# Attention and graph layer on one core: W's packets, mask and projection in another order

### What is the reference?

```python
# L0: x is 96 x 1024, all weights 1024 x 1024, mask[n, m] from the edge list
q, k, v = x @ wq.T + bq, x @ wk.T + bk, x @ wv.T + bv
q2, k2, v2 = (q @ wiq.T + biq), (k @ wik.T + bik), (v @ wiv.T + biv)     # split into 16 heads of 64
scores = jnp.einsum('hnd,hmd->hnm', q2, k2) * scale + mask[None]
attn = jax.nn.softmax(scores, axis=-1)
out = jnp.einsum('hnm,hmd->hnd', attn, v2)                               # heads joined: 96 x 1024
x = _layernorm(x + out @ wo.T + bo)
# L1
h = x @ W
al, ar = h @ a[0, :d], h @ a[0, d:]
e = jnp.exp(-leaky_relu(al[src] + ar[dst], 0.1))
h_prime = segment_sum(e[:, None] * h[dst], src) / (segment_sum(e, src)[:, None] + EPS)
x = _layernorm(x + elu(h_prime))
```

### What does the change do?

- Each of W's DMAs of 512 columns is cut into two of 256 columns, so a contiguous run is 1 KB instead of 2 KB; the semaphores count 128 instead of 64 for a unit.
- W's second unit is loaded behind tile 15 instead of behind tile 13. ScalarE adds up W's products later, the last of them behind the evacuations of the probabilities.
- The transposed edge count and the mask are made two tiles earlier on VectorE (behind tile 15), one tile earlier on TensorE. The probabilities are scaled one tile earlier for three of the four banks, one a tile.
- The first heads' probabilities are transposed behind wiv's second tile instead of its third, and mixed in the middle of the third instead of the fourth. VectorE evacuates the mixes behind tiles 23 and 25 instead of 24 and 26.
- The projection goes by tiles: both sums over the first mix for wo's tiles 0 and 1, then the second's, then tiles 2 and 3 each whole. Before, all four tiles took the first mix and then all four the second.

```diff
--- before.py
+++ after.py
@@ -66,7 +66,8 @@
     BANDED_OUT = (T_WQ, T_WK, T_WV, T_WO)
 
     W_UNITS = tuple(range(TILES, TILES + 4))
-    UNITS = (*range(13), W_UNITS[0], 13, W_UNITS[1], *range(14, 22), W_UNITS[2], 22, W_UNITS[3], *range(23, TILES))
+    UNITS = (*range(13), W_UNITS[0], 13, 14, 15, W_UNITS[1], *range(16, 22), W_UNITS[2], 22, W_UNITS[3],
+             *range(23, TILES))
 
     BANK_ORDER = (0, 2, 1, 3)
 
@@ -78,9 +79,9 @@
     SPREAD_AT = (12, 13)
     EDGES_AT = 12
 
-    SUMS_AT = {13: (0, 1), 14: (2,), 15: (3, 4), 16: (5,), 17: (6, 7)}
-
-    SCALES_AT = {21: (0,), 22: (2,), 23: (1, 3)}
+    SUMS_AT = {15: (0, 1), 16: (2,), 17: (3, 4), 18: (5,)}
+
+    SCALES_AT = {20: (0,), 21: (2,), 22: (1,), 23: (3,)}
 
     MASK_AT = (18, 19, 20, 21)
 
@@ -88,9 +89,9 @@
     X_ROWS = 56
     SP_MORE = {(3, 1): 2}
 
-    LOADS_AT = {0: (5,), 1: (6,), 2: (7,), 3: (8, 9), 4: (10,), 5: (11,), 6: (12,), 7: (W_UNITS[0], 13),
-                8: (W_UNITS[1],), 9: (14,), 10: (15,), 11: (16,), 12: (17,), 13: (18,), 14: (19, 20), 15: (21,),
-                16: (W_UNITS[2],), 17: (22, W_UNITS[3]), 18: (23,), 19: (24,)}
+    LOADS_AT = {0: (5,), 1: (6,), 2: (7,), 3: (8, 9), 4: (10,), 5: (11,), 6: (12,), 7: (W_UNITS[0],), 8: (13,), 9: (14,),
+                10: (15,), 11: (W_UNITS[1],), 12: (16, 17), 13: (18,), 14: (19, 20), 15: (21,), 16: (W_UNITS[2],),
+                17: (22, W_UNITS[3]), 18: (23,), 19: (24,)}
 
     EVEN_BANDS, ODD_BANDS = (0, 1), (2, 3)
 
@@ -326,9 +327,11 @@
 
             gw = gat_w.rearrange("(a k b) n -> a b k n", a=4, k=KC)
             ks = slice(KC // 2 * (g // 2), KC // 2 * (g // 2) + KC // 2)
-            cols = slice(HALF * (g % 2), HALF * (g % 2) + HALF)
-            for a in bands:
-                queue.dma_start(w_cols[32 * a:32 * a + 32, ks, cols], gw[a, :, ks, cols]).then_inc(gat_w_in[g], 16)
+            for q in range(2 * (g % 2), 2 * (g % 2) + 2):
+                cols = slice(TR * q, TR * q + TR)
+                for a in bands:
+                    queue.dma_start(w_cols[32 * a:32 * a + 32, ks, cols], gw[a, :, ks, cols]
+                                    ).then_inc(gat_w_in[g], 16)
 
         def load(queue, unit, bands):
 
@@ -453,13 +456,13 @@
                                             ).then_inc(wa_prod_ready, 1)
 
             for g in range(2):
-                pool.wait_ge(gat_w_in[g], 64)
+                pool.wait_ge(gat_w_in[g], 128)
             products(range(0, KC))
             link(nc.gpsimd.tensor_tensor(wsum[:, :], w_cols[:, 0, 0:3 * P], w_cols[:, 1, 0:3 * P], ALU.add))
             for k in range(2, KC // 2):
                 link(nc.gpsimd.tensor_tensor(wsum[:, :], wsum[:, :], w_cols[:, k, 0:3 * P], ALU.add))
             for g in range(2, 4):
-                pool.wait_ge(gat_w_in[g], 64)
+                pool.wait_ge(gat_w_in[g], 128)
             products(range(KC, POOL_TURNS))
             for k in range(KC // 2, KC):
                 ins = nc.gpsimd.tensor_tensor(wsum[:, :], wsum[:, :], w_cols[:, k, 0:3 * P], ALU.add)
@@ -576,18 +579,19 @@
                 if tile == 18:
                     exps(0)
             exps(2)
+            exps(1)
             load(act, T_WO + 1, ODD_BANDS)
-            exps(1)
+            exps(3)
+            evacuate_v2(0)
+            evacuate_probsT((0, 2))
             load(act, T_WO + 2, ODD_BANDS)
-            exps(3)
+            add_up((6, 7))
             load(act, T_WO + 3, ODD_BANDS)
-            evacuate_v2(0)
-            add_up((8, 9, 10))
-            evacuate_probsT((0, 2))
-            add_up((11, 12))
+            add_up((8,))
+            evacuate_probsT((1, 3))
+            add_up((9,))
             evacuate_v2(1)
-            evacuate_probsT((1, 3))
-            add_up((13,))
+            add_up((10, 11, 12, 13))
             act.wait_ge(mean_psum, 1)
             nc.scalar.activation(mean_rows[:, :], misc[1][:, 0:N], ACT.Copy).then_inc(mean_rows_ready, 1)
             act.wait_ge(rstd_ready, 1)
@@ -732,7 +736,7 @@
 
                 dve.wait_ge(gat_a_spread, 2)
                 for g in range(4):
-                    dve.wait_ge(gat_w_in[g], 64)
+                    dve.wait_ge(gat_w_in[g], 128)
                 for i, k in enumerate(ks):
                     if i:
                         dve.wait_ge(wa_dve_ready, i)
@@ -792,7 +796,7 @@
                     soften_weights()
                 if tile == EDGES_AT + 2:
                     read_edges()
-                if tile == EDGES_AT + 5:
+                if tile == EDGES_AT + 3:
                     read_count()
                     build_mask()
                 if tile == MASK_AT[0]:
@@ -801,9 +805,9 @@
                     mask_scores(BANK_ORDER[MASK_AT.index(tile)])
                 for b in SCALES_AT.get(tile, ()):
                     scale_probs(b)
-                if tile == 24:
+                if tile == 23:
                     evacuate_oT(0)
-                if tile == 26:
+                if tile == 25:
                     evacuate_oT(1)
             products_with_a((6, 7))
             residual_1(0)
@@ -976,7 +980,7 @@
                                                 dst_pair[:, c, :, :].rearrange("p s n -> p (s n)"), start=False,
                                                 stop=(c == EC - 1))
                     last.then_inc(edges_psum, 1)
-                if tile == EDGES_AT + 2:
+                if tile == EDGES_AT + 1:
                     pe.wait_ge(count_copied, 1)
                     pe.wait_ge(gat_a_cols_ready, 1)
                     nc.tensor.transpose(wide[1][0:N, 0:N], count[:, :], ident[0:N, 0:N]).then_inc(countT_psum, 1)
@@ -1037,23 +1041,27 @@
                                                    probs[:, hh, :], ident[0:N, 0:N])
                     last.then_inc(probsT_psum, 1)
 
-            for tile in (T_WIV, T_WIV + 1, T_WIV + 2):
+            for tile in (T_WIV, T_WIV + 1):
                 row_products(tile, 0)
                 row_products(tile, 1)
             transpose_probs((0, 2))
-            row_products(T_WIV + 3, 0)
+            row_products(T_WIV + 2, 0)
             pe.wait_ge(probsT_ready, 2)
             mix_heads(0)
+            row_products(T_WIV + 2, 1)
+            row_products(T_WIV + 3, 0)
+            transpose_probs((1, 3))
             row_products(T_WIV + 3, 1)
-            transpose_probs((1, 3))
             pe.wait_ge(oT_ready, 1)
             pe.wait_ge(probsT_ready, 4)
             project(0, 0, (0, 1))
             mix_heads(1)
-            for t in range(1, TPM):
+            project(1, 0, (0, 1))
+            pe.wait_ge(oT_ready, 2)
+            project(0, 1, (0, 1))
+            project(1, 1, (0, 1))
+            for t in (2, 3):
                 project(t, 0, (0, 1))
-            pe.wait_ge(oT_ready, 2)
-            for t in range(TPM):
                 project(t, 1, (0, 1))
 
             def graph_products(part, ks):
@@ -1093,7 +1101,7 @@
                 last.then_inc(agg_psum, 1)
 
             for g in range(4):
-                pe.wait_ge(gat_w_in[g], 64)
+                pe.wait_ge(gat_w_in[g], 128)
             pe.wait_ge(yT_ready, 4)
             pe.wait_ge(wa_ready, POOL_TURNS)
             pe.wait_ge(wa_dve_ready, 2 * KC - POOL_TURNS)
```

### Where does the old version spend its time?

The page is one execution under the profiler, slowest core; times in us unless marked ns, Lnnn a source line. Parts: engine busy times, 40 slices in busy tenths (PEclk is TensorE's granted clock), DMA queues, the critical chain, the costliest instruction groups (busy, mean ns, idle before and its releaser), DMA issues.

```text
span 143.7 us, 3921 instructions
## 1 busy us (share of the span) xinstructions
PE 126.5 (88%) x1598; PEld 112.6 (78%) x1598; DVE 104.6 (73%) x207; ACT 54.1 (38%) x158; POOL 74.7 (52%) x76
## 2 busy tenths in 40 slices
PE   5969989899999999979999979997769999999920
PEld 5858989697999999978999867674658998877810
DVE  0366648579999995577899999949988635755462
ACT  3101211487644322053492494656680000163210
POOL 6997699999000075499969400099995000100010
PEclk9999999999999999999999999999999999999995
DMA  2899999999999999999999999999940000000003
GB/s 111 241 298 326 338 291 345 329 346 349 349 347 337 317 316 320 338 351 347 347 349 346 326 315 327 324 347 351 347 159 7 5 0 5 0 0 0 0 0 109
DMA packets 34250, 34.71 MB, mean 241 GB/s; under 512 B 3104, under 2 KB 31976, under 8 KB 34232
## 3 DMA queue, kind: packets, MB, share of 16 engines
q1 hardware_dynamic: 17110, 17.54, 40.0%
q10 hardware_dynamic: 16578, 16.82, 38.3%
q0 software_dynamic: 544, 0.12, 0.5%
HBM read 34.06 MB, written 0.39 MB: 240 GB/s over the span
## 4 chain that ended last, share of the span: by engine, by line
PE 34%; DMA 33%; issue 13%; DVE 6%; POOL 5%; ACT 3%; ACTq 3%; POOLq 0%; DVEq 0%
PE acc L919 22%; DMA raw<-in_L_gnn_wik 10%; DMA raw<-in_L_gnn_wk 9%; DMA gat_w_sb<-in_L_gnn_W 9%; PE misc L1024 6%; DMA raw<-in_L_gnn_wq 5%; DVE wt L646 4%; POOL wa_prod L452 3%; ACTq L322 2%; POOL scratch L452 1%; PE acc L1063 1%; PE wide L933 1%; PE acc L1007 1%; PE misc L991 1%; DVE small L715 1%
## 5 line engine op out<-in xcount | busy, mean ns | idle before, releaser
L646 DVE STREAM_TRANSPOSE wt<-raw 128x1024 f32<-128x1024 f32 x56 | 66.9, 1225 | 18.1 <-DMA raw<-in_L_gnn_wq 6.5
L919 PE MATMUL acc<-xT,wt 128*64 128x96 f32 (+1 forms) x576 | 40.4, 258 | 3.1 <-DVE wt L646 2.9
L919 PEld LDWEIGHTS acc<-xT,wt 128*64 128x64 f32 (+1 forms) x576 | 38.1, 155 | 6.0 <-DVE wt L646 2.3
L452 POOL TENSOR_TENSOR wa_prod<-gat_w_sb,gat_a_all 128x1024 f32<-128x1024 f32 x10 | 21.6, 2185 | 4.8 <-DVE gat_a_all L782 3.6
L933 PE MATMUL wide<-wt,vT 128*96 128x256 f32 x64 | 14.7, 383 | 2.0 <-DVE wt L646 1.1
L473 POOL TENSOR_TENSOR small<-small 96x1 f32<-96x1 f32 x2 | 1.1, 567 | 28.8 <-DVE small L719 28.8
L452 POOL TENSOR_TENSOR scratch<-gat_w_sb,gat_a_all 128x1024 f32<-128x1024 f32 x4 | 8.8, 2192 | 12.4 <-DMA gat_w_sb<-in_L_gnn_W 12.4
L933 PEld LDWEIGHTS wide<-wt,vT 128*96 128x96 f32 x64 | 10.1, 163 | 5.9 <-DVE wt L646 1.7
L919 PE MATMUL acc<-kT,wt 128*64 128x96 f32 (+1 forms) x192 | 13.2, 257 | 1.2 <-DVE wt L646 1.2
L919 PEld LDWEIGHTS acc<-kT,wt 128*64 128x64 f32 (+1 forms) x192 | 12.7, 155 | 1.5 <-ACT k2T L510 1.0
L919 PE MATMUL acc<-qT,wt 128*64 128x96 f32 (+1 forms) x192 | 13.2, 257 | 0.1
(11 more groups left out here) (172 smaller groups left out, 170.6 us busy)
## 6 DMA issues: line engine op xcount, KB each, us to landing
raw<-in_L_gnn_wq SPq DMA_DIRECT2D x17, 128.0 KB, 7.4
raw<-in_L_gnn_wiq SPq DMA_DIRECT2D x8, 256.0 KB, 11.5
raw<-in_L_gnn_wiq ACTq DMA_DIRECT2D x8, 256.0 KB, 11.4
raw<-in_L_gnn_wik SPq DMA_DIRECT2D x8, 256.0 KB, 12.8
raw<-in_L_gnn_wik ACTq DMA_DIRECT2D x8, 256.0 KB, 13.2
gat_w_sb<-in_L_gnn_W SPq DMA_DIRECT2D x8, 256.0 KB, 12.0
gat_w_sb<-in_L_gnn_W ACTq DMA_DIRECT2D x8, 256.0 KB, 11.3
raw<-in_L_gnn_wv SPq DMA_DIRECT2D x8, 256.0 KB, 11.4
```

The source lines that it names most:

```text
L452: nc.gpsimd.tensor_tensor(rooms[turn % 3], w_cols[:, k, :], gat_a_all[:, side, :], ALU.mult).then_inc(wa_prod_ready, 1)
L646: nc.vector.transpose(o, i).then_inc(wt_ready, 1)
L919: last = nc.tensor.matmul(acc[turn % 2][c:c + cols, j * N:(j + 1) * N], wt[:, slot, at:at + cols], rhs[:, k, :], start=(k == 0), stop=(k = ...
```

### How fast was the old version?

| | |
|---|---|
| time, median of 3 runs | 144.86 us (143.62 to 145.76) |
| the profiled execution's own time | 145.49 us |
| its span in the profile | 143.7 us |
| PE, PEld busy | 126.5 us (88%), 112.6 us (78%) |
| DVE, ACT, POOL busy | 104.6 us (73%), 54.1 us (38%), 74.7 us (52%) |
| read from HBM | 34.06 MB |

### What was expected?

The weight stream was taken to pace the kernel to about 106 us, then a serial tail, TensorE being the new bound. Projection end at 113.3 instead of 118.4: 5 us less, 0.5 kept back, so 140.3 us (138.0 to 142.9).

### Did it help?

Faster: a run takes 1.3% less time than it did.

The changed kernel takes 143.79 us (median of 20 runs) against 145.49 us of the kernel before (20 runs beside them): a ratio of 0.9868, 95% interval 0.9836 to 0.99. That is 1.3% or 1.9 us faster, where 140.3 us and some 5 us less were forecast. The ratio, and the 1.9 us worked out from it, leave out slow runs, over 1.5% above the quickest of their kernel (8 of the changed kernel's 20); the medians of all runs lie 1.7 us apart. The profiled execution took 143.60 us, with a span of 141.8 us.

A forecast was written before the change was run, and what follows sets the result against it.

The forecast's parts named there:

- The mask, the later W unit and the additions moved on ScalarE have slack, I think.: Work moved on VectorE, TensorE and ScalarE ahead of the projection: claimed to have slack, with no cost counted.
- The start of the last 224 matmuls: TensorE's projection: wo's second tile, ready at 105.3 us before, was to be ready at 103.7, and 224 matmuls follow.
- the projection's end: TensorE's last projection matmul: forecast at 113.3 us instead of 118.4; the last tile alone would allow 112.3.
- Length: Duration of the last 224 projection matmuls on TensorE, forecast at 9.55 us.
- the unchanged tail behind: The tail after the projection's end: claimed to stay unchanged.
- 160 of the 256 projection matmuls start only when VectorE has finished the last wo tile.: Projection before the change: 160 matmuls start after 111.5 us and take 6.82; only 64, 2.7 us, have to follow that tile.
- W's packets: Weight stream while W lands: at 347 GB/s instead of 318 and 323, 0.9 and 1.0 us shorter; half, 1 us, counted.
- The 0.5 us kept back for these issues: Allowance of 0.5 us, taken off the 5 us gain, for added DMA issues on ScalarE.
- The stream's end: End of the weight stream: the last tiles of wiv and all of wo were to come 1 us earlier.
- the way in which the prediction feared a slower kernel: ScalarE's loads of wo's last two tiles start some 7 us late, the stream runs dry: about 148 us; slower, chance 0.04.

### Why was the prediction wrong?

**The main cause.** The change gave 1.9 us instead of 5, and for 1.6 of the missing 3.1 us the cause is shown: it moved the first scaling of probabilities on VectorE ahead of the transposition of wiv's second tile, while the exponentials that the scaling needs came no earlier on ScalarE (85.41 us, against 83.90 before). VectorE works through its program in order and stood still for 3.05 us, so TensorE got that tile 3.0 us later than it could have. TensorE had already idled 1.43 us for an evacuation on ScalarE and worked 1.10 us; it idled 1.52 us more for the tile, and then ran at a granted clock of 0.53 from 89.8 to 93.4 us, so that the 16 matmuls of that tile took 5.35 us. With this one scaling put back behind the tile, the first of the two gaps stayed (1.44 us), the second went, the clock stayed at 1.00, and the kernel took 141.8 us, 0.9757 of the kernel before (0.9726 to 0.9787), against 0.9868 (0.9836 to 0.99) of the whole change. That is 3.5 us gained, so 1.5 of the 5 us are still missing there.

The half clock isn't needed for the loss. It was not in every execution of the changed kernel: five of the 20 had a mean granted clock of 0.993 to 0.996 over the span, too high for that stretch (3.60 us at 0.53 take 0.012 off the mean). They took 143.51 us in the median, 1.7 more than with the scaling put back. Nine at 0.973 to 0.976, like the profiled one at 0.974, took 143.78, and five at 0.966 or 0.967 took 145.16 to 146.39. What the half clock adds to the kernel's time is therefore not isolated; the 1.7 us below are TensorE's busy time in one execution.

The section from wiv's first products to the projection's last, by its length and TensorE's busy time in it (the first two numbers behind the stretch). The kernel before:

```profile
85.90:118.40 32.50, 28.85 (x401) 23.69 (x402) 25.43 (x41) 13.91 (x42) 16.59 (x10) 1.00 0.68 210
```

The changed kernel:

```profile
83.20:116.30 33.10, 30.14 (x402) 24.27 (x401) 25.56 (x39) 19.95 (x62) 24.78 (x15) 0.95 0.79 225
```

The changed kernel with the scaling put back:

```profile
84.00:114.30 30.30, 28.44 (x402) 23.23 (x401) 25.71 (x39) 19.80 (x62) 23.86 (x15) 1.00 0.75 237
```

The gaps shrank from 3.65 us (32.50 - 28.85) to 2.96 only, and the half clock added 1.7 us of busy time (30.14 - 28.44). So the section, which was to become shorter, became 0.6 us longer in the profiled execution. What was gained there is that it starts 2.7 us earlier; with the scaling put back it is 2.2 us shorter than before as well.

On the clock, the Trainium skill, TensorE: Matmul & The Clock Gate, section "What's actually happening", says that "the default state is throttled, and activity releases the throttle". The two traces agree: 0.53 after the two gaps, 1.00 where only one gap of 1.44 us was left.

**The failed step: "The mask, the later W unit and the additions moved on ScalarE have slack, I think."** No row stood behind it, and the wait of the first bank's scaling, which was moved ahead as well, is not in the sum at all: it was put at nothing. The masked scores were ready at 76.9 us and their exponentials began at 85.41: ScalarE stood in DMA issues until 81.8 us and from then until 85.4 in three additions of W's products, where two had stood before, and further issues. With W's packets of 2 KB put back alone the issues were 2.1 us shorter and VectorE waited 1.24 us; the part of the additions was not isolated. In the kernel before nobody waited for these exponentials, since the scaling came some 5 us behind them:

```profile
83.90 0.38 ACT L519 ACTIVATE probs<-probs,small 96x96 f32<-96x96 f32 x1 [0.19 <-issue]
...
90.30 0.17 DVE L747 RECIPROCAL misc<-small 96x4 f32<-96x4 f32 x1
```

**The start of the last 224 matmuls (forecast 103.7 us, measured 106.83).** This is the term that was mis-sized: its 3.1 us are all of the 3.0 us by which the projection's end was missed (forecast 113.3, measured 116.29). It was taken from the time at which wo's second tile is ready, as if TensorE were free then. But TensorE had a full chain of work from 90.07 us on, so its start was set by wiv's second tile. With the scaling put back it was 104.83, still 1.1 us late: there too TensorE had work from 88.21 us on, with one gap of 0.42 us for wiv's last tile. Length (forecast 9.55, measured 9.46) and the unchanged tail behind (25.3 and 25.5 us) were right.

**"160 of the 256 projection matmuls start only when VectorE has finished the last wo tile."** True, and yet no loss: TensorE did other matmuls until 0.17 us before. The new order alone, put into the kernel before, gave 0.9988 (0.9953 to 1.0023). The order is worth something only where TensorE comes to the projection before the last tile is turned, as it does in the changed kernel: with the old order put back there it waited 2.2 us for VectorE, and took 0.9967 instead of 0.9868 of the time before.

**W's packets (1 us counted, half of what W landing at 347 GB/s would give).** The rate was right where W's second half lands, 323 to 346 GB/s, but the packet size is only a part of it: with 2 KB packets put back alone the rate was still 337. The size of the gain was also read from one execution: with the projection's new order alone in the kernel before, whose packets are of 2 KB, the two stretches moved 338 and 336 GB/s in the profiled execution, instead of 318 and 323. And the smaller packets were not free: four DMAs instead of two for W's last unit took ScalarE 3.04 instead of 0.94 us, right ahead of the exponentials. With 2 KB packets put back the time was 0.9837 (0.9803 to 0.9871) of the time before, against 0.9868, no difference that can be told. The 0.5 us kept back for these issues named the right engine and was too little.

**The stream's end (1 us earlier counted).** It ended some 1 us later, because ScalarE's loads of wo's last tiles came late, the way in which the prediction feared a slower kernel. No cost of it shows: with these loads issued early the stream ended earlier again and the time was 0.9836 (0.9779 to 0.9893) of the time before, against 0.9868. The loads were late because TensorE was: with the scaling put back, and they left where the change had put them, the stream kept 344 to 348 GB/s from 100 to 103 us. Putting them early and the scaling back gave 142.48 us, no better than the scaling alone, since the loads then held up ScalarE's evacuations and TensorE waited 1.70 us for them.

**What stays open.** Where the 2.7 us by which wiv's products start earlier come from was not isolated. TensorE's waits of 0.83 and 0.34 us for wik's last tiles, at 62.9 and 66.3 us in the kernel before, are gone, which agrees with W's second unit having moved behind those tiles; no run undid that alone. But they are gone too in the profiled execution of the kernel before with the projection's new order alone, where that unit stands in its old place, and wiv's products start at 84.64 us there:

```profile
84.64 7.12 PE L933 MATMUL wide<-wt,vT 128*96 128x256 f32 x32 [0.95 <-ACT vT L510]
```

So 1.3 of the 2.7 us lie within what two executions of the same instructions up to there differ by. Open as well is what holds the 1.5 us that are still missing with the scaling put back.

### What carries over to other kernels?

An instruction moved ahead on one engine brings its wait with it, and on an in-order engine all behind it waits too: before moving it, read from the trace when its input is produced, and count the DMA issues on the producing engine. When a half clock stands in the profile, look whether the other executions had it before it is given the blame. A rate or a wait read from one execution may be that execution's: read it in a second one. A later start of a long run of work is no loss when the engine was busy with other work until then: ask what it did in the microsecond before.

### What did the runs show of the hardware?

- One DMA issue on ScalarE took some 0.45 us of its sequencer, whether it moved 128 KB or 256 KB, and up to 2.4 us for single ones late in the stream (2.38 us at 87.1 us in the kernel before). Activations behind it in the program waited: 4.32 us, in which seven issues ended.
- From 99 to 101 us, when ScalarE's loads had nearly run out in the changed kernel, the two queues together moved 212 to 220 GB/s, against 347 with both full; by the trace's packets 193 to 200 of that was SyncE's. The Trainium skill, DMA: Bandwidth & Descriptors, section "Issuing engines are not separate DMA queues", says that issuing from several engines saves only issue time. This stretch does not bear that out, but it does not separate the queue from the place either: SyncE's loads fill only one half of the partitions.
- W in runs of 1 KB streamed no slower than in runs of 2 KB: 346 against 337 GB/s from 79 to 93.4 us, other loads among them, with all else as changed (one profiled execution each).
